# Contexts, keys and experts turned on TensorE instead of by DMA, output weights and the first output group brought forward, and a new order at the end of each attention unit

**Profile.** The page is one execution under the profiler, slowest core; times in us unless marked ns, Lnnn a source line. Parts: engine busy times, 40 slices in busy tenths (PEclk is TensorE's granted clock), DMA queues, the critical chain, the costliest instruction groups (busy, mean ns, idle before and its releaser), DMA issues.

```text
span 3069.9 us, 57365 instructions; the slowest of 8 cores (3034.9 to 3069.9 us)
## 1 busy us (share of the span) xinstructions
PE 2903.3 (95%) x20256; PEld 1597.9 (52%) x20256; DVE 1604.2 (52%) x2295; ACT 1454.9 (47%) x2082; POOL 120.7 (4%) x227
## 2 busy tenths in 40 slices
PE   3999999999979999998999999999999988999999
PEld 2545555555534444444466666656656654444444
DVE  3525666666622220011399999999999993000000
ACT  3416666666621110001188888888888883000000
POOL 0000000000100100000000000000000010000000
PEclk8889999999989999999999999999999999999999
DMA  9524444444398898546212222232222226577652
GB/s 221 136 34 64 70 66 63 64 70 70 54 206 217 212 241 185 131 97 144 52 36 51 37 40 47 37 51 36 38 51 37 43 46 134 127 151 156 143 130 69
DMA packets 162354, 295.97 MB, mean 96 GB/s; under 512 B 89232, under 2 KB 97424, under 8 KB 148880
## 3 DMA queue, kind: packets, MB, share of 16 engines
q0 software_dynamic: 39568, 155.37, 30.9%
q1 hardware_dynamic: 104080, 103.38, 13.0%
q10 hardware_dynamic: 18432, 33.56, 2.9%
HBM read 386.80 MB, written 41.42 MB: 139 GB/s over the span
## 4 chain that ended last, share of the span: by engine, by line
PE 84%; DMA 9%; issue 3%; DVE 2%; ACT 2%; SPq 0%; ACTq 0%; DVEq 0%; POOL 0%; POOLq 0%
PE PS L331 28%; PE PS L441 26%; PE PS L308 8%; PE PS L319 8%; PE PS L401 8%; DMA PP<-x 4%; PE PS L378 4%; DMA QC<-cst 2%; PE PS L366 2%; DVE stats L465 1%; PE PS L345 1%; ACT wqsb L587 1%; DMA wqsb<-xn 1%; DMA xnT<-wo 1%; ACT cst L646 1%
## 5 line engine op out<-in xcount | busy, mean ns | idle before, releaser
L331 PE MATMUL PS<-xnT,wqsb 128*128 128x512 bf16 x4096 | 1009.8, 382 | 9.3 <-ACT QC L635 4.3
L441 PE MATMUL PS<-xnT,QC 128*128 128x512 bf16 x4096 | 916.5, 381 | 18.6 <-PE PS L441 6.4
L542 DVE SCALAR_TENSOR_TENSOR S<-basesb,PS 128x1024 f32<-128x1024 f32 (+7 forms) x768 | 671.8, 902 | 132.8 <-PE PS L401 127.7
L547 DVE TENSOR_REDUCE cols<-S 128x1 f32<-128x128 f32 (+15 forms) x512 | 658.5, 1286 | 90.6 <-DVE S L542 74.8
L662 ACT COPY PP<-PS 128x1024 bf16<-128x1024 bf16 (+7 forms) x768 | 561.4, 766 | 277.2 <-PE PS L319 276.5
L441 PEld LDWEIGHTS PS<-xnT,QC 128*128 128x128 bf16 x4096 | 400.7, 98 | 506.5 <-issue 34.2
L331 PEld LDWEIGHTS PS<-xnT,wqsb 128*128 128x128 bf16 x4096 | 390.8, 98 | 468.3 <-issue 72.4
L672 ACT ACTIVATE PP<-S,cols 128x128 bf16<-128x128 f32 (+15 forms) x512 | 615.2, 1202 | 13.9 <-DVE cols L547 13.7
L563 DVE TENSOR_TENSOR S<-PS,S 128x512 f32<-128x512 f32 x128 | 88.4, 691 | 822.5 <-PE PS L441 794.5
L308 PE MATMUL PS<-V,PP 128*128 128x129 bf16 x4352 | 332.7, 221 | 68.5 <-ACT cst L646 64.6
L308 PEld LDWEIGHTS PS<-V,PP 128*128 128x128 bf16 x4352 | 277.4, 98 | 216.6 <-issue 160.0
(11 more groups left out here) (54 smaller groups left out, 681.4 us busy)
## 6 DMA issues: line engine op xcount, KB each, us to landing
xnT<-wo POOLq DMA_DIRECT2D x144, 512.0 KB, 23.7
wqsb<-wq POOLq DMA_DIRECT2D x64, 1024.0 KB, 10.2
S<-x SPq DMA_DIRECT2D x128, 256.0 KB, 6.7
out<-S ACTq DMA_DIRECT2D x128, 256.0 KB, 6.5
PP<-x SPq DMA_DIRECT2D x12, 2048.0 KB, 19.5
S<-x SPq DMA_DIRECT2D x4, 2048.0 KB, 14.7
QC<-awt POOLq DMA_DIRECT2D x8, 1024.0 KB, 29.2
xn<-wqsb SPq DMA_DIRECT2D x7, 1024.0 KB, 13.3
```

Source lines behind the costliest of these rows:

```text
L331: mm = E.matmul(bank(6).rearrange("p (t n) -> p t n", t=4), wqs[:, h % 2, k, :], xnT[:, tt * 4:(tt + 1) * 4, k, :], start=(k == 0), stop=( ...
L441: mm = E.matmul(bank(OB[g % 64 % 3]), lhs, wo_r[:, gi % WOS, i % 4, :], start=(i == 0), stop=(i == KO - 1))
L542: E.scalar_tensor_tensor(s_ring(c, s)[:, ka:kz], base[:, S - q0 + ka:S - q0 + kz], SLOPES[h], slot(part % 2)[:, 0:kz - ka], ALU.mult, ALU. ...
L547: E.tensor_reduce(c_nm[s % 4], s_ring(c, s)[:, 0:parts[-1][1]], axis=AX.X, op=ALU.max, negate=True).then_inc(v_m, 1)
```

**Starting point.**

| what | value |
|---|---|
| time, median of 3 runs | 3068.13 us |
| profiled execution, its time | 3071.47 us |
| its span on the slowest core (core 5); fastest core | 3069.9 us; 3034.9 us |
| TensorE busy | 2903.3 us (95%) |
| VectorE, ScalarE busy | 1604.2 us (52%), 1454.9 us (47%) |
| chain that ended last: TensorE, DMA | 84%, 9% |
| mean granted TensorE clock, core 5 / core 6 | 0.976 / 0.987 |
| TensorE's waits: values for the scaled contexts | 64.6 us in 58 waits, longest 8.2 us |
| TensorE's waits: first matmul for the identity's load | 20.1 us |
| TensorE's waits: turning a tile for its load from DRAM | 13.6 us |

**Computes.**

```python
xn = layernorm(x)                                   # x: 8 x 2048 x 4096, one row of 8 per core
q  = (xn @ Wq).reshape(b, s, 32, 128)               # 32 query heads
k, v = split(xn @ Wkv)                              # one key/value head of 128 for all
scores = q @ k.T * scale + slope[h] * (pos_k - pos_q)   # causal, 2048 positions
ctx  = softmax(scores) @ v
# mixture of 64 rank-8 experts: top 16 of the router's scores, softmax over them
gate = softmax_over_top16((xn @ Wq_w.T) @ keys.T)
z    = (xn @ A_w.T) * gate (repeated 8 times)
out  = x + ctx @ Wo + 2 * z @ B_w.T
```

**Patch.** Contexts, keys and gated experts are turned by transposes on TensorE and copied out of PSUM by ScalarE, where DMA transposes did it. `cst` becomes a ring of six pairs of units. The last four groups of query matmuls are put in another order, so that the first half of `xnT` comes free earlier, and the first eight slots of output weights are loaded then. The first output group runs within the last seven units, and the second is interleaved with what is left of them. In a unit's end the transposes precede the values, and VectorE takes the reciprocal ahead of the row maximum. ScalarE makes all copies of turned tiles, which VectorE shared before. The second half's tiles have four input buffers instead of three. At the start, the identity is loaded first, and the first tile's moments come ahead of the router's copies.

```diff
+CR = 6
+QSEQ = [(h, tt) for h in range(H - 2) for tt in range(2)] + [(30, 0), (31, 0), (30, 1), (31, 1)]
+def context_pairs(s):
+    h, qt = divmod(s, NT)
+    if s >= UN or qt not in (2, 3):
+        return []
+    return [x for x in range(4 * h - 9 + 2 * qt, 4 * h - 7 + 2 * qt) if x >= 0]
...
-    xn_in = [wq_f[:, 4096:8192], PP_f[:, 0:4096], PP_f[:, 4096:8192]]
+    xn_in = [wq_f[:, 4096:8192], PP_f[:, 0:4096], PP_f[:, 4096:8192], wq_f[:, 0:4096]]
...
+    def tc(x):
+        return bank(3).bitcast(BF16)[:, (x + 1) % 4 * 256:(x + 1) % 4 * 256 + 256]
...
     def p_sync(E):
-                    E.dma_start_transpose(out=kT[:, tok * 128:(tok + 1) * 128].rearrange("p (a n) -> p a n", a=1),
-                                          in_=kb[:, n % 2, :]).then_inc(t_k[n % 2], 16)
-                    E.dma_start_transpose(out=zgT[:, ORDER[c][i - AL - 2]], in_=zg[:, n % 2, :]).then_inc(t_z[n % 2], 16)
-                    E.dma_start_transpose(out=QC[:, t0:t0 + 4, u // NT, :], in_=cst[:, hf % 2, :]).then_inc(t_c[hf % 2], 16)
...
     def p_pool(E):
+        E.dma_start(out=ident[:], in_=dident).then_inc(l_id, 16)
...
             for j in range(8 * WOG):
                 if j == 0:
+                    E.wait_ge(p_q, 64 * c + QSEQ.index((31, 0)) + 1)
+                if j == 8:
                     E.wait_ge(p_q, 64 * (c + 1))
...
     def p_tensor(E):
+        def context_transpose(c, xs, j):
+            n = c * UN // 2 + xs[j]
+            if j == 0:
+                E.wait_ge(a_av, 2 * (c * UN // 2 + xs[-1]) + 2)
+                if n:
+                    E.wait_ge(a_c, n)
+            for i in range(2):
+                mm = E.transpose(tc(xs[j])[:, i * 128:(i + 1) * 128], cst[:, (2 * n + i) % (2 * CR), :], ident[:])
+            mm.then_inc(p_c, 1)
...
             for s in range(UN):
-                for i, (ka, kz) in enumerate(unit_parts(c, qt)):
-                    if i == 1:
-                        query_matmuls(c, 72 + 8 * s, 76 + 8 * s)
...
-                query_matmuls(c, (76 if c else 72) + 8 * s, 80 + 8 * s)
+                xs = context_pairs(s)
+                scores(c, s, 0)
+                query_matmuls(c, 72 + 8 * s, 76 + 8 * s)
+                for j in range(len(xs)):
+                    context_transpose(c, xs, j)
+                if c:
+                    scores(c, s, 1)
+                query_matmuls(c, 76 + 8 * s, 80 + 8 * s)
+                if s >= UN - 7:
...
+                    output_matmuls(c, 0, 4 * (s - UN + 7), 4 * (s - UN + 8))
+                if s >= LT:
+                    transposes(c, s - LT)
                 if s >= LAG[c]:
                     values(c, s - LAG[c])
-                if s >= LT:
-                    transposes(c, s - LT)
...
+            output_matmuls(c, 0, 28, 32)
+            values(c, UN - 3)
+            output_matmuls(c, 0, 32, 35)
+            transposes(c, UN - 2)
+            E.wait_ge(v_b, PART[(c, UN)])
+            output_matmuls(c, 1, 0, 8)
+            for j in range(3):
+                context_transpose(c, [123, 124, 125], j)
...
     def p_vector(E):
...
+                    if s >= LAG[c]:
+                        one_over_sum(c, s - LAG[c])
                     E.wait_ge(v_b, PART[(c, s + 1)])
                     ...
                     E.tensor_reduce(c_nm[s % 4], s_ring(c, s)[:, 0:parts[-1][1]], axis=AX.X, op=ALU.max,
                                     negate=True).then_inc(v_m, 1)
-                if s >= LAG[c]:
+                else:
                     one_over_sum(c, s - LAG[c])
...
     def p_scalar(E):
+            def context_out(xs, j):
+                h, t = divmod(2 * xs[j], NT)
+                E.wait_ge(p_c, c * UN // 2 + xs[-1] + 1)
+                E.copy(QC[:, t:t + 2, h, :], tc(xs[j]).rearrange("p (t n) -> p t n", t=2)).then_inc(a_c, 1)
...
```

More of the change, by code:

```diff
@@ L125, in bank, with tp, turned @@
         return PS[:, i * 512:(i + 1) * 512]
-    def tp(part):
-        return bank(4 + part % 2).bitcast(BF16)
+    def tp(turn):
+        return bank(4 + turn % 2).bitcast(BF16)
+    def turned(e):
+        return bank(2 + e % 4).bitcast(BF16)
+    def tc(x):
+        return bank(3).bitcast(BF16)[:, (x + 1) % 4 * 256:(x + 1) % 4 * 256 + 256]
     def slot(i):
@@ L152, in build_program @@
     l_r = sems("l_r", 4)
-    l_xn = sems("l_xn", 3)
-    t_k, t_z = sems("t_k", 2), sems("t_z", 2)
-    t_c = sems("t_c", 2)
+    l_xn = sems("l_xn", 4)
     st_wr, st_xn, st_o = sem("st_wr"), sems("st_xn", 2), sems("st_o", 4)
[L160 to L167, removed]
+    p_wr, p_x, p_kt, p_zt, p_kv, p_z, p_q, p_s, p_t, p_av, p_c, p_wo, p_o = (sem(n) for n in (
+        "p_wr", "p_x", "p_kt", "p_zt", "p_kv", "p_z", "p_q", "p_s", "p_t", "p_av", "p_c", "p_wo", "p_o"))
+    v_set, v_wr, v_st, v_ln, v_g, v_z, v_b, v_m, v_rz, v_o = (sem(n) for n in (
+        "v_set", "v_wr", "v_st", "v_ln", "v_g", "v_z", "v_b", "v_m", "v_rz", "v_o"))
+    a_wr, a_ln, a_xn, a_x, a_k, a_v, a_s, a_ge, a_q, a_e, a_t, a_av, a_c = (sem(n) for n in (
+        "a_wr", "a_ln", "a_xn", "a_x", "a_k", "a_v", "a_s", "a_ge", "a_q", "a_e", "a_t", "a_av", "a_c"))
     PART = {}
@@ L176, in build_program @@
         PART[(c, UN)] = n
+    TILE = {}
+    n = 0
+    for c in range(NC):
+        for i in range(EARLY if c else 1):
+            TILE[(c, "x", i)] = n
+            n += 4
+        for i in range(NT + AL + 2):
+            if 0 <= i - 1 < NT:
+                TILE[(c, "k", i - 1)] = n
+                n += 1
+            if (EARLY if c else 1) <= i + 1 < NT:
+                TILE[(c, "x", i + 1)] = n
+                n += 4
+            if 0 <= i - AL - 1 < NT:
+                TILE[(c, "z", i - AL - 1)] = n
+                n += 1
+        TILE[(c, "end")] = n
     def xn_src(c, i):
@@ L189, in load_xn @@
             def load_xn(i):
[L190 to L191 removed]
+                if i >= 4:
+                    E.wait_ge(p_x, 4 * (NT + i - 3))
                 E.wait_ge(st_xn[(i - 1) % 2], 16 * ((i - 1) // 2 + 1))
[L193 removed]
+                E.dma_start(out=xn_in[i % 4], in_=dxn[i]).then_inc(l_xn[i % 4], 16)
             if c == 0:
@@ L197, in p_sync @@
                     E.dma_start(out=xb[t], in_=dx[t * 128:(t + 1) * 128, :]).then_inc(l_x[t], 16)
-                E.wait_ge(a_wr, 1)
-                E.dma_start(out=dwr, in_=wrt).then_inc(st_wr, 16)
-            for i in range(NT + AL + 2):
+            for i in range(NT):
                 if c == 0 and i + 2 < NT:
@@ L204, in p_sync @@
                 if c == 0 and i + 2 == NT:
+                    E.wait_ge(a_wr, 1)
+                    E.dma_start(out=dwr, in_=wrt).then_inc(st_wr, 16)
                     E.dma_start(out=base[:], in_=dbase).then_inc(l_base, 16)
-                if c and EARLY <= i < NT:
+                if c and 4 <= i < NT:
                     load_xn(i)
[L208 to L211, removed]
-                    E.dma_start_transpose(out=kT[:, tok * 128:(tok + 1) * 128].rearrange("p (a n) -> p a n", a=1),
-                                          in_=kb[:, n % 2, :]).then_inc(t_k[n % 2], 16)
-                if i >= AL + 2:
-                    n = n0 + i - AL - 2
-                    E.wait_ge(v_z, n + 1)
-                    E.dma_start_transpose(out=zgT[:, ORDER[c][i - AL - 2]], in_=zg[:, n % 2, :]).then_inc(t_z[n % 2], 16)
[L218 to L223, removed]
-                    E.dma_start_transpose(out=QC[:, t0:t0 + 4, u // NT, :], in_=cst[:, hf % 2, :]).then_inc(t_c[hf % 2], 16)
             E.wait_ge(p_av, (c + 1) * UN)
@@ L244, in p_sync @@
                             load_xn(2)
+                            E.wait_ge(st_xn[0], 16 * 4)
+                            load_xn(3)
                     if g >= 4:
@@ L314, in transposes @@
             for i, (ka, kz) in enumerate(unit_parts(c, u % NT)):
-                part = PART[(c, u)] + i
-                if part >= 2:
-                    E.wait_ge(a_t, part - 1)
+                turn = PART[(c, u)] + i
+                if turn >= 2:
+                    E.wait_ge(a_t, turn - 1)
                 for k in range(ka, kz, 128):
-                    mm = E.transpose(tp(part)[:, k - ka:k - ka + 128], p_ring(c, u)[:, k:k + 128], ident[:])
+                    mm = E.transpose(tp(turn)[:, k - ka:k - ka + 128], p_ring(c, u)[:, k:k + 128], ident[:])
                 mm.then_inc(p_t, 1)
+        def context_transpose(c, xs, j):
[7 more added lines that the diff above has]
+            mm.then_inc(p_c, 1)
         def query_matmuls(c, lo, hi):
             for i in range(lo, min(hi, H * 64)):
[L324 to L327, removed]
+                p, k = divmod(i, NK)
+                h, tt = QSEQ[p]
+                if k == 0:
                     E.wait_ge(l_wq[h % 2], 16 * (c * 16 + h // 2 + 1))
-                if k == 0 and gq:
-                    E.wait_ge(a_q, gq)
+                    if c * 64 + p:
+                        E.wait_ge(a_q, c * 64 + p)
                 mm = E.matmul(bank(6).rearrange("p (t n) -> p t n", t=4), wqs[:, h % 2, k, :],
```

(187 more changed lines are left out.)

48 lines of the change are left out of this document (22 added, 26 removed).

**Estimate beforehand.** TensorE was taken to bound the kernel, so only its idle stretches, low clock beside them and new work count: 3068 - 30 - 17 - 15 - 5 - 20 + 33 = 3014 us, range 2985 to 3048.

**After the run.** The kernel now needs 0.7% less time.

The changed kernel took 3047.58 us (median of 5 runs, lowest 3045.44) against 3068.13 us: a ratio of 0.993, 95% interval 0.9916 to 0.9943. That is 20.5 us where 54 were forecast. Set against the kernel before twice more, it gave 0.9936 (0.9914 to 0.9957) on one chip and 1.0006 (0.9996 to 1.0017) on another, so on that chip nothing is left of the 20.5 us. Three explanations for the missing 33 us stood ahead of it: a transpose costs more than forecast, the second loop has not got faster, or the output product waits for its weights.

What follows compares the result with a forecast made beforehand.

Steps and rivals of the forecast that it cites:

- Waits of the second loop: Second loop and its end: TensorE waits 46.2 us for scaled contexts; transposes before values and an earlier reciprocal save 20 us.
- The contrary case: Second loop: the early reciprocal waits for values, VectorE loses 0.5 us in each of 256 units; 3122 us; slower 0.04.
- Between the halves: Between the halves, 45 us hold 29.83 us of work; the fourth input buffer should give 15 us with the clock.
- The ends of the two loops: Where each loop gives way to output: output matmuls with early weights fill last units, saving 30 of 42 and 17 of 23 us.
- The turning on TensorE: TensorE turns 512 context blocks and about 80 of keys and experts; 592 transposes at 55 ns add 33 us.
- The start: Kernel start: putting the first tile's moments ahead of the router copies may give 5 us.

**Why the prediction was wrong.**

**The main cause of the measured gain is a stretch of low clock on some cores of the kernel before; the savings that were forecast and the work that was added cancel.** In the kernel before, two to six cores, always in pairs (0 and 1, 2 and 3, and so on), were slower for a time. In its trace four cores ran from 85 to 90 us until 217 or 250 us at a granted clock of 0.81, between the two levels of 1.2 and 2.4 GHz, and ended 15 to 35 us later than the others: core 5 at 3069.9 us, core 6, at full clock from 85 us on, at 3034.9. On the chip where a ratio of 0.9936 was measured, all six runs of the kernel before had such a pair and none of the three of the changed kernel. On another chip none of 14 runs of the kernel before had one, it took about 3049 us, and the ratio was 1.0006 (0.9996 to 1.0017). The cores at full clock end alike: 3039.6 us on average before, 3039.1 after.

Why the changed kernel was without the stretch where it gained stays open. Six runs with it against three without it on one chip suggest that the change had a part in that, as a side effect that nobody had forecast; that was not shown. The change does not keep the stretch away in general: one run of eight of the changed kernel had a low pair on the chip with the ratio of 1.0006. Nor does the order of the start decide it: on a third chip two of 16 runs of the kernel before had a low pair, five of eight with the new start alone in it, and two of six of the changed kernel with the old start. That 3047.58 us lies just inside the forecast range of 2985 to 3048 us is luck.

The Trainium skill, "TensorE: Matmul & The Clock Gate", Part 1, tells of a third state of the clock at 13/16, 81.2%, in which a peak-current limit holds a whole die. The trace agrees on the level (0.81, and 32 matmuls of the expert projection in 8.40 us where full clock gives 6.9). On what is held it differs, and the measurement decides: here it was one pair of cores on each die, while the die's other pair ran at 1.00, and they were back at full clock at about 217 and 250 us.

**Waits of the second loop, 20 us counted on: nothing came.** The prediction took TensorE's waits for scaled contexts, 31 us in the loop, for time to be had by turning the probabilities ahead of the values and taking the reciprocal ahead of the row maximum. The waits did go. Two others, 42.8 us together, took their place.

TensorE's waits from 1510 to 2480 us before, core 6 (line 308 values, 331 queries):

```profile
PE PS L308 <- ACT cst L646: 31.0, 37, 1.3
PE PS L331 <- ACT QC L635: 0.2, 1, 0.2
```

After, core 6 (line 395 scores waiting for the bias, 361 query matmuls for their bank):

```profile
PE PS L395 <- DVE S L602: 21.5, 60, 0.8
PE PS L361 <- ACT QC L710: 21.3, 31, 0.7
```

VectorE's waits in the same stretch before, core 6 (line 542 bias, 547 row maximum):

```profile
DVE S L542 <- PE PS L401: 33.9, 90, 0.7
DVE cols L547 <- DVE S L542: 31.3, 178, 0.5
DVE cols L547 <- ACT PP L672: 11.5, 63, 0.5
```

And after, core 6 (line 573 reciprocal, waiting for values):

```profile
DVE cols L573 <- PE PS L329: 74.0, 90, 1.3
DVE cols L609 <- issue: 1.9, 5, 0.4
DVE cols L573 <- issue: 0.8, 4, 0.2
```

These waits of VectorE add up to 76.7 us before and to 76.7 after; only what it waits for changed. In the trace, units with long rows go at VectorE's pace, and in the units behind them TensorE has the more work. One unit of each kind, changed kernel, core 4: in the first, with rows of 1920, the reciprocal starts with no wait and TensorE waits 0.70 us for the query bank; in the second, with rows of 1280, VectorE waits 1.32 us for the values.

```profile
2212.27 0.16 DVE L573 RECIPROCAL cols<-PS 128x1 f32<-128x1 f32 x1
2212.52 2.15 DVE L609 TENSOR_REDUCE cols<-S 128x1 f32<-128x1920 f32 x1
2212.79 1.02 PE L361 MATMUL PS<-xnT,wqsb 128*128 128x512 bf16 x4 [0.70 <-ACT QC L710]
...
2225.02 0.17 DVE L573 RECIPROCAL cols<-PS 128x1 f32<-128x1 f32 x1 [1.32 <-PE PS L329]
2225.19 1.49 DVE L609 TENSOR_REDUCE cols<-S 128x1 f32<-128x1280 f32 x1
```

With the old order put back into the changed kernel the loop took 32.75 us a head, with the new one 32.82, and with the new one and no contexts turned 32.16, against 32.25 before. So the order is worth 0.1 us a head either way. The contrary case, VectorE losing 0.5 us in each unit and the time rising to 3122 us, did not happen. Its price was also some 40 us too high by its own terms: it left VectorE 40 us of free time, where 898 busy of 980 us leave 82.

**Between the halves, 15 us counted on: a wait behind the wait.** The prediction took the gap for one wait, that of the second half's first tiles for their way through DRAM, and had a fourth input buffer end it. That wait, 14.5 us on core 6 (13.6 us on core 5), is gone. The expert weights, 4 MB in four transfers issued at the same place, now end the idle time; before, they had landed meanwhile. The chain of waits, start and us, core 5 before:

```profile
1398.61 20.00 DMA wqsb<-xn
```

Core 4 after, and TensorE's waits between 1300 and 1480 us on core 6 (line 459 is the expert projection):

```profile
1357.96 37.56 DMA QC<-awt
```

```profile
PE PS L459 <- DMA QC<-awt: 10.1, 2, 6.4
PE PS L424 <- DVE cst L564: 2.3, 2, 1.2
PE PS L443 <- DVE S L625: 1.5, 1, 1.5
```

These three waits are 13.9 us where one of 14.5 us was. The stage from the first loop's end to the second half's first query matmul is 2 us longer, not 15 shorter.

**The ends of the two loops, 47 us counted on: right in mechanism, 36 or 37 came.** Output matmuls were to fill the idle time there, and they did. The first end was sized on core 5, whose 125 us had a clock of 0.85 and 96.87 us of matmuls, and 30 us were counted on; over the cores at full clock it gave 23. Core 6 had nearly the same end (100.88 us at 0.86), so the choice of core does not explain the 7 us; why they are missing stays open. The second gave 13 or 14 of 17.

**The turning on TensorE, 33 us added, 28 of it for contexts: right in mechanism, a few us short.** Transposes of contexts take 55 ns each, and the loops became 0.51 and 0.57 us a head slower, 16 and 18 us. With the contexts not turned, so that the output product works on the queries in their place, the kernel took 3012.66 and 3019.26 us, some 32 us less. The first loop became 14 us shorter by it, which is the price of its 256 transposes, and the second 21 us: there the turning costs more than TensorE's own time for it.

**The start, 5 us: right for the start alone.** With the new start alone in the kernel before, the runs without a low pair took 3043.44 to 3044.44 us, some 5 less than the kernel before on that chip. In the changed kernel it doesn't show: the first query matmul begins at 169.5 us before and 169.6 after, and keys and experts are now turned ahead of it.

On cores at full clock the terms are the two slower loops, their two ends and the stage between the halves: 16 + 18 - 23 - 14 + 2 = -1 us, in line with the ratio of 1.0006. So the steps that failed are the 20 us from the waits of the second loop and the 15 us between the halves, neither of which came, and 10 or 11 us of the ends. The baseline failed as well: the 3068 us from which all of it was taken held a stretch of low clock that no term of the sum concerned.

**What to carry to other kernels.**

Look at spans and clock by core before sizing anything: if some cores of the kernel before end 30 us ahead of others on the same work, size the change on those, and compare on more than one chip before calling a gain its own. Where two engines are each at over 90% of a loop and take turns at being the slower, a wait that is removed comes back under another name: compare the pace a head, and not the sum of one kind of wait. When a transfer that ends last is taken away, look for the next one issued at the same place.

**What was not expected of the hardware.**

A granted clock of 0.81 on single pairs of cores: all six runs on one chip have a pair with a lowered mean clock, and on another chip none of 14 runs of the same kernel has one. In the trace of the kernel before, pairs are at 0.81 from 85 to 90 us on and leave it at 217 and 250 us. Core 6 and core 5 had run the same matmuls up to there, with gaps in the same places, though not all of the same length. With the old start put back into the changed kernel, one pair fell to 0.81 only at about 2925 us. What decides it stays open.
